# A graph kernel: the longest slot's rest moves to an empty slot, and the gather ring grows from four units to six

**Trace summary.** How to read it: one execution, slowest core, us unless ns; L and a number is a source line. 1 busy time by engine, 2 the same in 40 slices (tenths; PEclk the granted TensorE clock), 3 DMA queues, 4 the chain that set the end, 5 groups by cost and what they waited for, 6 DMA issues and landing times. The chain is left out here.

```text
span 2740.2 us, 25364 instructions
## 1 busy us (share of the span) xinstructions
PE 1680.7 (61%) x6320; PEld 1268.4 (46%) x6320; DVE 1346.4 (49%) x3338; ACT 1010.0 (37%) x2407; POOL 1780.4 (65%) x1810
## 2 busy tenths in 40 slices
PE   0520038787676650267767767888788877788007
PEld 0420025555443440145645456766667666677006
DVE  8998836665999597313210032333333333332347
ACT  6620025454333330134544322444434443444106
POOL 1000647777777777777777777777777777777730
PEclk9965559999556585589986679999999999999558
DMA  6001353343334585433333311111111111111408
GB/s 207 0 8 60 129 178 114 114 115 117 109 112 117 161 271 154 107 102 98 101 103 106 104 32 43 35 34 42 42 42 42 27 42 42 42 42 42 164 22 309
DMA packets 105325, 255.51 MB, mean 93 GB/s; under 512 B 34542, under 2 KB 53784, under 8 KB 102042
## 3 DMA queue, kind: packets, MB, share of 16 engines
q0 software_dynamic: 72464, 135.26, 19.5%
q1 hardware_dynamic: 30224, 111.35, 11.2%
q10 hardware_dynamic: 2554, 7.97, 1.0%
HBM read 189.52 MB, written 68.19 MB: 94 GB/s over the span
## 5 line engine op out<-in xcount | busy, mean ns | idle before, releaser
L1449 POOL DMA_INDIRECT a_rows<-tab_gat,a_stage x760 | 729.7, 960 | 237.8 <-issue 231.1
L1238 POOL DMA_INDIRECT row_buf<-tab_gnn,tile_lists x557 | 557.5, 1001 | 186.5 <-issue 167.0
L1421 PE MATMUL sum_ps<-row_buf,Dr 128*128 128x256 f32 x1114 | 420.2, 512 | 308.3 <-DMA row_buf<-tab_gnn,tile_lists 307.4
L1640 PE MATMUL yp<-room 128*128 128x256 f32 x1568 | 415.5, 428 | 178.5 <-ACT room L1663 178.5
L1421 PEld LDWEIGHTS sum_ps<-row_buf,Dr 128*128 128x128 f32 x1114 | 251.5, 249 | 447.8 <-DMA row_buf<-tab_gnn,tile_lists 275.5
L1640 PEld LDWEIGHTS yp<-room 128*128 128x128 f32 x1568 | 336.6, 218 | 252.3 <-ACT room L1663 185.5
L1269 ACT ACTIVATE Dr<-cst,tile_lists 128x128 f32<-128x128 f32 x833 | 254.4, 387 | 538.3 <-PE sum_ps L1421 519.2
L1630 PE MATMUL hid<-XT,room 128*128 (+2 forms) x1600 | 352.7, 376 | 11.5 <-PEq L1079 11.5
L1238 POOL DMA_INDIRECT room<-tab_gnn,tile_lists x276 | 277.9, 1007 | 87.3 <-issue 72.9
L1630 PEld LDWEIGHTS hid<-XT,room 128*128 128x128 f32 x1600 | 300.6, 191 | 51.9 <-issue 11.6
L1475 DVE TENSOR_TENSOR a_e<-a_rows,kept 128x20 f32<-128x20 f32 x152 | 29.6, 195 | 526.8 <-DMA a_rows<-tab_gat,a_stage 519.6
(11 more groups left out here) (330 smaller groups left out, 2107.0 us busy)
## 6 DMA issues: line engine op xcount, KB each, us to landing
y_rest<-y_sb SPq DMA_DIRECT2D x24, 1024.0 KB, 3.9
src_rowsa<-room SPq DMA_DIRECT2D x32, 512.0 KB
XT<-y_rest SPq DMA_DIRECT2D x24, 512.0 KB, 10.1
a_rows<-tab_gat,a_stage POOLq DMA_INDIRECT x760, 2.4
room<-y_rest SPq DMA_DIRECT2D x19, 512.0 KB, 14.9
row_buf<-tab_gnn,tile_lists POOLq DMA_INDIRECT x557, 2.8
tab_gnn<-X SPq DMA_DIRECT2D x7, 896.0 KB, 7.3
x_again<-in_x SPq DMA_DIRECT2D x1, 6250.0 KB, 38.9
```

Of the source, the lines that this page charges most:

```text
L1238: pool.indirect_dma_start(rows[t % ROWS], None, tab_gnn, row_index(idx_i, t)).then_inc(landed[t % ROWS // 2], 16)
L1421: pe.matmul(ps[w % 3], Dr[:, t % (2 * BATCH_D), :], rows[t % ROWS], start=(j == 0), stop=(j == TPW - 1)).then_inc(summed, 1)
L1449: pool.indirect_dma_start(rows[:, q, r, :], None, tab_gat, row_index(stage[:, q, :], r)).then_inc(landed[q], 16)
L1640: mm = pe.matmul(yp[e_][:, v, :], hh[:, e_, k, v * P:(v + 1) * P], w2_sb[:, e_, k, :], start=(k == 0), stop=(k == FT - 1))
```

**Old kernel.**

| | us |
|---|---|
| median of three runs | 2734.39 |
| profiled execution, its own time | 2741.97 |
| its span in the trace | 2740.2 |
| GpSimd busy in the span | 1780.4 |
| VectorE / ScalarE busy | 1346.4 / 1010.0 |
| TensorE busy (matmul) | 1680.7 |
| 2400 to 2480 us: GpSimd / TensorE busy, of 80 | 60.48 / 64.90 |
| 2540 to 2580 us: GpSimd / TensorE busy, of 40 | 30.85 / 0.00 |
| 2610 to 2645 us: GpSimd / TensorE busy, of 35 | 21.85 / 0.00 |
| 2645 to 2740 us: GpSimd / VectorE / TensorE busy, of 95 | 0.00 / 74.99 / 54.30 |

**Computes.**

```python
h = (x_flat @ W_gat).reshape(M, HEADS, NUM_EXPERTS)          # HEADS = NUM_EXPERTS = 4
e = leaky_relu(a_src[src] + a_dst[dst], negative_slope=0.2)
ee = exp(e - segment_max(e, dst)[dst])
alpha = ee / (segment_sum(ee, dst)[dst] + 1e-16)
agg = segment_sum(h[src] * alpha[:, :, None], dst) + b_gat
scores = layernorm(agg).reshape(M, HEADS, NUM_EXPERTS).mean(1)   # top 2 of 4, softmax
for ei in range(NUM_EXPERTS):
    out = out + g[..., None] * (gelu(x @ W1[ei] + b1[ei]) @ W2[ei] + b2[ei])
```

**Patch.** The longest slot (slot 0) of each partition keeps only as many edges as slot 1 has; the rest of them is listed in slot 49, the empty one, with a running maximum and sum of its own. The gate section merges the two parts. The ring has six units in two halves of three. Each turn of the shared loop holds two iterations of the ring instead of three, with the same two pairs of windows, and ScalarE does its gelu before its part of the half. The number of full iterations is the number of i with 6i + 3 below the number of units, 24 at least, and one half more follows the last. Several counters of finished steps now share one semaphore.

```diff
-GAT_RING = 4
+GAT_RING = 6
-AHEAD_PAIRS, TURNS = 2, 3
+AHEAD_PAIRS, TURNS = 2, 2
...
 def order_vector(dve, link, t):
+        left = t["left"]
+        link(dve.tensor_scalar(left[:, 0:W], b[:, 0:W], -1.0 / 64, float(SORTED), ALU.mult, ALU.add))
+        link(dve.tensor_tensor(left[:, W:SLOTS], left[:, 0:1], left[:, 1:2], ALU.subtract))
+        link(dve.tensor_copy(left[:, 0:1], left[:, 1:2]))
...
+        link(dve.tensor_tensor(b[:, W:SLOTS], b[:, 0:1], left[:, 0:1], ALU.add))
...
 def plan_vector(dve, link, t, per, least):
-        link(dve.tensor_scalar(multiple, iota, float(per), None, ALU.mult))
+        link(dve.tensor_scalar(multiple, iota, float(per), float(per // 2), ALU.mult, ALU.add))
...
-                sources_gpsimd(pool, ta, range(W - LATE, W))
+                sources_gpsimd(pool, ta, range(W - LATE, SLOTS))
...
-        def exp_half(act, it, h):
+        def exp_half(act, it, h, more=True):
...
-                stage_indices(act, ta, it, q, 1, stage, staged[h], GAT_RING)
+                if more:
+                    stage_indices(act, ta, it, q, 1, stage, staged[h], GAT_RING)
...
 own_vector
+                 dve.tensor_copy(own[:, W:SLOTS, GATV + HEADS:GATW], own[:, 0:1, GATV + HEADS:GATW]))
+                 dve.tensor_copy(top_score[:, W:SLOTS, :], top_score[:, 0:1, :]))
...
         def gather_all(pool):
-            with pool.Fori(0, iterations(pool, ta, GAT_RING)) as it:
+            n = iterations(pool, ta, GAT_RING)
+            with pool.Fori(0, n) as it:
                 for h in range(2):
                     gather_half(pool, it, h)
+            gather_half(pool, n, 0)
...
 ScalarE, shared loop
                     for half in range(2 * TURNS):
-                        exp_half(act, s * TURNS + half // 2, half % 2)
                         for u in units_of(half):
                             gelu(act, s * PER_LOOP + (FIRST_UNITS + u), u % EXPERTS, 2 * P)
+                        exp_half(act, s * TURNS + half // 2, half % 2)
...
                 with act.Fori(LOOPS * TURNS, n) as it:
                     for h in range(2):
                         exp_half(act, it, h)
+                exp_half(act, n, 0, False)
...
 VectorE, behind its last full iteration
+                attend_half(dve, n, 0)
+                dve.nop(nofuse=True)
...
 gate section, ScalarE and VectorE
+                act.activation(ends[:, :, :], ends[:, :, :], ACT.Exp).then_inc(a_out, 1)
...
+                link(dve.tensor_tensor(tops[:, :, :], top_score[:, 0:1, :], top_score[:, W:SLOTS, :], ALU.max))
+                link(dve.tensor_tensor(ends[:, :, :], top_score[:, ::W, :], tops[:, :, :].to_broadcast([P, 2, HEADS]), ALU.subtract))
+                dve.sem_inc(a_in, 1)
+                dve.wait_ge(a_out, 1)
+                link(dve.tensor_tensor(shares[:, :, :].rearrange("p c (h e) -> p c h e", h=HEADS),
+                                       state[:, ::W, :].rearrange("p c (h e) -> p c h e", h=HEADS),
+                                       ends[:, :, :].unsqueeze(3).to_broadcast([P, 2, HEADS, EXPERTS + 1]), ALU.mult))
+                link(dve.tensor_tensor(state[:, 0:1, :], shares[:, 0:1, :], shares[:, 1:2, :], ALU.add))
```

More of the change, by code:

```diff
@@ L93, with link_on @@
 T_OF, T_NEXT, T_LAST, T_END = 0, SPREAD * P, SPREAD * P + P, SPREAD * P + 2 * P
-def link_on(eng, sem):
-    n = [0]
+def link_on(eng, sem, n=None):
+    n = [0] if n is None else n
     def link(*steps):
@@ L148, in build @@
     tick = [lambda us: None]
+    sort_n = [0]
     x_again = nc.dram_tensor("x_again", [NODES, D], F32).ap()
@@ L169, in edge_list @@
         t["lists_d"] = nc.dram_tensor("lists_d" + tag, [2, UNITS_MAX], I32).ap()
-        for n in ("left", "run", "copy", "times"):
-            t[n] = sb(n + tag, [P, W])
+        for n in ("left", "run", "copy"):
+            t[n] = sb(n + tag, [P, SLOTS])
+        t["times"] = sb("times" + tag, [P, W])
         t["upto"] = sb("upto" + tag, [P, SLOTS])
@@ L376, in order_vector @@
     def order_vector(dve, link, t):
-        link(dve.memset(ks[0][:, :], BIG_DEGREE), dve.memset(most[:, W:SLOTS], 0.0))
+        link(dve.memset(ks[0][:, :], BIG_DEGREE))
         link(dve.tensor_scalar(ks[1][:, 0:W], deg[:, :], -64.0, 64.0 * SORTED, ALU.mult, ALU.add))
@@ L395, in order_vector @@
         link(dve.tensor_tensor(b[:, :], a[:, :], t["kw"][:, :], ALU.subtract))
-        link(dve.tensor_scalar(t["left"][:, :], b[:, 0:W], -1.0 / 64, float(SORTED), ALU.mult, ALU.add))
+        left = t["left"]
+        link(dve.tensor_scalar(left[:, 0:W], b[:, 0:W], -1.0 / 64, float(SORTED), ALU.mult, ALU.add))
+        link(dve.tensor_tensor(left[:, W:SLOTS], left[:, 0:1], left[:, 1:2], ALU.subtract))
+        link(dve.tensor_copy(left[:, 0:1], left[:, 1:2]))
         dve.sem_inc(t["cap_ready"], 1)
@@ L406, in order_vector @@
              dve.tensor_reduce(b[:, 0:W], hot, AX.X, ALU.add))
[L408 to L412, removed]
+        link(dve.tensor_tensor(b[:, W:SLOTS], b[:, 0:1], left[:, 0:1], ALU.add))
+        link(dve.tensor_copy(ki[:, 0:SLOTS], b[:, 0:SLOTS]))
+        link(dve.tensor_scalar(row_i[:, :], ki[:, 0:SLOTS], ROUNDS - 1, None, ALU.bitwise_and),
+             dve.tensor_scalar(ki[:, 0:SLOTS], ki[:, 0:SLOTS], 5, None, ALU.logical_shift_right))
+        link(dve.tensor_copy(row_f[:, :], row_i[:, :]), dve.tensor_copy(t["run"][:, :], ki[:, 0:SLOTS]))
+        link(dve.tensor_scalar(t["copy"][:, :], row_f[:, :], float(SORTED // ROUNDS + 1), 1.0, ALU.mult, ALU.add),
              dve.tensor_scalar(b[:, 0:W], t["kw"][:, 0:W], node_id[:, 0:1], None, ALU.add))
@@ L472, in indices_vector @@
     def indices_vector(dve, link, t):
[L474 to L477, removed]
+        by_slot = t["idx"][:, 0:ROUNDS, :].rearrange("p r s -> p s r")
+        link(dve.tensor_tensor(by_slot, iota[:, 0:ROUNDS].unsqueeze(1).to_broadcast([P, SLOTS, ROUNDS]),
+                               t["left"][:, :].unsqueeze(2).to_broadcast([P, SLOTS, ROUNDS]), ALU.is_lt))
+        dve.wait_ge(t["src_got"], 16 * SLOTS)
         link(dve.scalar_tensor_tensor(raw[:, :, :], raw[:, :, :], zero_row, by_slot, ALU.subtract, ALU.mult))
         link(dve.tensor_scalar(by_slot, raw[:, :, :], zero_row, None, ALU.add),
-             dve.tensor_scalar(t["idx"][:, 0:ROUNDS, W:SLOTS], iota[:, 0:ROUNDS].unsqueeze(2), 0.0, zero_row, ALU.mult, ALU.add),
              dve.tensor_scalar(t["idx"][:, ROUNDS, :], iota[:, 0:SLOTS], 0.0, zero_row, ALU.mult, ALU.add))
@@ L487, in most_gpsimd @@
         pool.wait_ge(t["cap_ready"], 1)
-        pool.partition_all_reduce(most[:, 0:W], t["left"][:, :], P, REDUCE_MAX).then_inc(t["most_ready"], 1)
+        pool.partition_all_reduce(most[:, :], t["left"][:, :], P, REDUCE_MAX).then_inc(t["most_ready"], 1)
     def sources_gpsimd(pool, t, slots):
@@ L535, in _ @@
                         pool.wait_ge(t["src_known"], 1)
-                        sources_gpsimd(pool, t, range(W))
+                        sources_gpsimd(pool, t, range(SLOTS))
                     @block.sync
@@ L630, in build @@
         zero, ones, last = sb("zero", [ROUNDS, ROUNDS]), sb("ones", [P, P]), sb("last", [1, P])
-        raw = sb("raw", [P, W, ROUNDS])
+        raw = sb("raw", [P, SLOTS, ROUNDS])
         row_f, row_i = sb("row_f", [P, SLOTS]), sb("row_i", [P, SLOTS], I32)
@@ L635, in build @@
         ki = sb("ki", [P, 64], I32)
-        most, nch, prow_f = sb("most", [P, SLOTS]), sb("nch", [P, SETS]), sb("prow_f", [P, W])
+        most, nch, prow_f = sb("most", [P, SLOTS]), sb("nch", [P, SETS]), sb("prow_f", [P, SLOTS])
         sc = [sb(f"sc{i}", [P, SETS]) for i in range(2)]
-        prow_i, nch_i = sb("prow_i", [P, W], I32), sb("nch_i", [P, 1], I32)
+        prow_i, nch_i = sb("prow_i", [P, SLOTS], I32), sb("nch_i", [P, 1], I32)
         slot_f, off_f, past_f = (sb(n, [P, UNITS_MAX // P]) for n in ("slot_f", "off_f", "past_f"))
@@ L711, in _ @@
             def _(dve):
-                link = link_on(dve, sort_s)
+                link = link_on(dve, sort_s, sort_n)
                 dve.wait_ge(c_in, 16)
@@ L815, in build @@
         tile_ps = win_ps[:, P:P + 2 * SPREAD].rearrange("p (k c) -> p k c", c=2)
-        place_in, h_even, h_odd, h_out, step2 = sems("place_loaded", "h_even_scaled", "h_odd_scaled", "h_stored", "degree_step")
+        place_in, h_even, h_odd, h_out = sems("place_loaded", "h_even_scaled", "h_odd_scaled", "h_stored")
         with nc.Block() as block:
@@ L843, in _ @@
             def _(dve):
-                link = link_on(dve, step2)
+                link = link_on(dve, sort_s, sort_n)
                 keys = te["keys_sorted"].bitcast(I32)
@@ L1050, in build @@
         landed = [sem(f"g_landed{c}") for c in range(ROWS // 2)]
-        (summed, squared, onehot, added, mix_s, w_in, centred, product, kv_sq, var_ok, root_ok, kv_ok, kv_used, bd_ok, bw_mm,
+        (summed, squared, onehot, added, w_in, centred, product, kv_sq, var_ok, root_ok, kv_ok, kv_used, bd_ok, bw_mm,
          bw_ok, m_mm, mx_ok, mid, room_free) = sems(
```

(31 more changed lines are left out.)

**Outcome.** The edit saved 1.2% of the run time.

| | before | after |
|---|---|---|
| median of four runs, us | 2734.59 | 2701.53 |
| lowest to highest | 2733.64 to 2736.58 | 2700.26 to 2702.40 |
| profiled execution, its own time | 2741.97 | 2702.34 |
| its span in the trace | 2740.2 | 2700.5 |

The ratio is 0.9878, with a 95% interval of 0.9861 to 0.9895: 33.1 us less. The two traces differ by more, 39.7 us, because the profiled execution of before took 7.4 us more than its median and that of after only 0.8.

What follows compares the result with a forecast made beforehand. The prediction took GpSimd's gathers to bound the GAT stage: -31.3 (gathers) - 4.6 (halves) - 4 (wait) + 4.8 (additions) = -35 us, to 2699 us, between 2692 and 2711.

Steps and rivals of the forecast that it cites:

- the number of gathers: GAT stage: 735 gathers instead of 760, 25 fewer at 1.25 us each, removing 31.3 us.
- GpSimd bounds the stage: GAT stage: GpSimd almost never waits for another engine, so the number of gathers and the cost of one decide.
- 145 to 148 units are needed: GAT lists: longest slot 0 and slot 1 estimated near 27 and 23; up to 147 units give n = 24.
- The rival, 148 units or more: GAT lists: n becomes 25, 765 gathers, near 2736 us, not faster; chances: within 0.2% 0.07, slower 0.05.
- One gather in ten takes 0.17 us more: GAT ring, at the turn of a half: 49 halves instead of 76 remove 4.6 us.
- Thirty gathers of run-ahead: GAT ring: thirty instead of twenty should hide most of GpSimd's single 6.4 us wait, worth 4 us.
- Gelu first relieves TensorE: Shared loop: the earlier gelu helps TensorE, which doesn't set the end; no saving of its own in the sum.
- +4.8 us of additions: GAT stage and gate section: added costs of a source gather, a third unit in the last half and the merge.
- one more gather of sources: Added source gather: costs up to 1.3 us.
- a third unit in the last half: End of the GAT stage: last gather to last update, 6.8 us before, grows by about 1.5 us.
- the merge of the two parts: Gate section: four small VectorE operations near 0.2 us each and an Exp with its handovers, 2 us.

**Why the prediction was nearly on the time, and which steps were off.**

The change saves 33.1 us (2734.6 to 2701.5; 35 were forecast, to 2699), and the main cause is the number of gathers: 735 instead of 760, at 1.25 us each, 31.2 us. A unit is five gathers; the lists need 147 units instead of 150, and the ring rounds them to 147 instead of 152. The split and the new rounding are both needed for these 25. Without the split, but with the rest of the change, the lists need 150 units instead of 147, 765 gathers are issued, and the kernel took 2736.6 us, not faster than before (ratio 1.0003). With the split alone in the ring of four 740 gathers are issued and it took 2714.5. With the split, the ring of six and gelu first but no half behind the last iteration 750 are issued and it took 2716.1. The time rises with the count throughout. The steps are not even, since the split in the ring of four also keeps a wait of 6.2 us and has 74 halves instead of 49.

Point by point:

- **GpSimd bounds the stage, so the count decides.** Right. In all seven kernels run, gathers follow each other at 1.25 us, and no other engine ever holds GpSimd for longer than 0.3 us, but for one wait in the ring of four with gelu last. The Trainium skill says in "Perfetto Trace Analysis", section "DMA Instruction — SWDGE (GPSIMD)", that the end which the profiler gives for such a DMA is the moment the last descriptor is written, not the end of the data movement. This trace agrees: a gather shows 0.94 us on GpSimd and lands 2.4 us after issue (median). So what a gather costs the stage is read from its 0.94 us and the 0.30 of issue, and not from its landing.
- **145 to 148 units are needed, so 24 full iterations and a half (147 units) do.** Right, and in part by luck: 147 units are the most that 24 iterations serve. The longest lists, of slot 0 and of slot 1, were estimated near 27 and 23 units and are 27 and 24. The rival, 148 units or more, was one unit away; the kernel without the split, with 25 iterations and 765 gathers, shows what it would have cost: 2736.6 us, where the forecast said about 2736.
- **One gather in ten takes 0.17 us more, at the turn of a half; 27 fewer halves save 4.6.** The place and the size of one were off, the sum not. The longer gather is not the one at the turn but most often the fourth of its half: 55 of the 76 halves before and 31 of the 49 after have a longer fourth gather (0.99 to 1.14 us). In the stage before, 966.3 us are 759 steps of 1.251 (949.8), the wait (6.1), one gather of 2.75 us (1.8) and 8.6 for 76 halves, 0.11 each. After, 921.8 us are 734 steps of 1.248 (916.3), one gather of 3.11 us (2.2) and 3.4 for 49 halves, 0.07 each. That is 5.2 us less. (The steps of 1.251 belong to the profiled execution of the kernel before and not to the kernel: with gelu first as its only edit it has steps of 1.248 too.)
- **Thirty gathers of run-ahead instead of twenty hide most of GpSimd's single wait of 6.4 us, worth 4 us.** The mechanism was right, and the wait went wholly. With the ring of six and gelu last VectorE still waits 4.8 us for its exponents behind the shared loop, but GpSimd doesn't wait and the kernel took 2700.8 us, the same as after. The forecast didn't say where the wait came from: the last gelus, late because they wait for TensorE, stand on ScalarE ahead of the Exp of a half.
- **Gelu first relieves TensorE, which doesn't set the end.** Right for the kernel after. But alone in the kernel before it takes the wait away as well and gave 2730.6 us against 2735.7, 5.1 us. It and the larger ring cure the same wait, and are not worth twice.
- **+4.8 us of additions: 1.3 for one more gather of sources, 1.5 for a third unit in the last half, 2 for the merge of the two parts.** Too small; this is the term that was mis-sized most. The start: from the last gather of the graph convolution to the first of the GAT stage 97.6 us before and 100.0 after, 2.4 us instead of at most 1.3. One extra gather of sources is 1.25; the rest is one gather of the nodes' own rows that took 4.21 us instead of 3.05, in every kernel with the source gather for slot 49, the one without the split too. The rows of before, then of after:

```profile
1610.46 3.05 POOL L1501 DMA_INDIRECT kept<-tab_gat,nodea  x1 [0.30 <-issue]
```

```profile
1610.27 4.21 POOL L1507 DMA_INDIRECT kept<-tab_gat,nodea  x1 [0.30 <-issue]
```

  The tail: last gather to last update grew from 6.8 to 8.3 us, as forecast, but from there to the gate section another 1.1 us came. It lies ahead of TensorE's first operation of the gate section, which starts 2.3 us behind the last update instead of 1.2; why is open. With the gelu last in the kernel after it is 2.3 to 2.4 too, but 1.1 in the kernel without the split, whose code is otherwise the same. The merge took 1.1 us, not 2. In all 2.4 + 2.6 + 1.1 = 6.1 us.

The sum by measured terms: -31.2 for the gathers, -5.2 for the halves, -5.1 for the wait (the median of gelu first alone), +6.1 is -35.4 us, against 33.1 measured. The remaining 2.3 us are within the interval of the ratio, which leaves room for 28.7 to 38.0 us. They are also within what the part ahead of the stage varies by: its last gather started between 1569.1 and 1573.7 us in the seven traces, latest in that of before.

The merge was cheap for a reason that can be read: its Exp is the function that ScalarE used last, so it starts 0.1 us after VectorE asks, and the load of the table for the square root, 1.28 us, runs while VectorE goes on with the merge and the division, long before the square root is asked for at 2616.7. On that load the Trainium skill, "ScalarE: Activation LUTs", section "What ACT_TABLE_LOAD costs", gives about 1283 ns and a drain of about 1380 ns more. The first agrees with the 1.28 us here. The second doesn't show: in the kernel before the load starts at 2533.08, 0.25 us behind the last gelu, and the next activation at 2534.37, 1.29 us later.

**What to carry to other kernels.**

Where a software-issued gather has a fixed price and its engine never waits, count the gathers and look at two places: the list that is longest because of one outlier, and the rounding at the end. Three units from the outlier and two from the rounding were worth 31 us together, while the same ring and the same half with 150 units instead of 147 brought nothing: compute the exact count first. It holds for these lists only, as 147 is just what 24 iterations and a half serve; the split alone in the ring of four, which serves 148, took 21.2 us off. Two cures for one wait (a deeper ring, an earlier gelu) pay once.

**What the runs showed of the hardware that was not expected.**

- One gather behind the start of the GAT block took 4.21 us instead of 3.05 in each of the five kernels that fetch sources for slot 49. Another took 2.6 in all. Both stand at the same place, second and third in their block, and nothing in the traces names a cause.
- From the last update of the stage to the first operation of the gate section VectorE was idle for 3.7 to 5.0 us in six kernels, where the profile names only issue, and for 1.5 us in the one with the split and the ring of six but without the extra half. TensorE begins the gate section 1.1 to 2.4 us behind the last update; VectorE follows 2.5 to 2.9 us behind TensorE in the six, and 0.25 in the one. Whether VectorE comes out of a loop or out of straight code doesn't decide it: three of the six come out of a loop.
- The longer gather of a half is most often its fourth, in all seven kernels, whether a half has ten gathers or fifteen. It costs 0.05 to 0.11 us a half on average, and nothing in the traces names a cause.
- A single gather took 2.75 us before and 3.11 us after, near 2545 us in both, the stretch where the experts' outputs are loaded and the DMA engines are busy three quarters of the time (0.73 and 0.75 from 2540 to 2580 us). It costs about 2 us once.
